# Attention scores as products over half the array's rows, into two banks at once

**Trace summary.** How to read it: one execution, slowest core, us unless ns; L and a number is a source line. 1 busy time by engine, 2 the same in 40 slices (tenths; PEclk the granted TensorE clock), 3 DMA queues, 4 the chain that set the end, 5 groups by cost and what they waited for, 6 DMA issues and landing times.

```text
span 457.6 us, 10520 instructions
## 1 busy us (share of the span) xinstructions
PE 421.7 (92%) x3339; PEld 320.8 (70%) x3339; DVE 332.7 (73%) x1128; ACT 262.4 (57%) x532; POOL 255.8 (56%) x359
## 2 busy tenths in 40 slices
PE   8788989999899999989888649999999999999994
PEld 7556767867677677867655436767676999999761
DVE  6859787999999999989666635554545677776484
ACT  5477877888888889665646213434343444445431
POOL 4676264658787877876746400354546655545241
PEclk9999989999999999999799959999999999999999
DMA  7029999305040302020101562565645888993294
GB/s 224 2 117 368 405 399 372 127 20 172 15 151 21 121 14 89 28 89 28 49 20 43 195 184 88 154 224 164 211 147 200 268 303 306 318 303 123 100 354 116
DMA packets 35591, 75.85 MB, mean 166 GB/s; under 512 B 5264, under 2 KB 19856, under 8 KB 35536
## 3 DMA queue, kind: packets, MB, share of 16 engines
q1 hardware_dynamic: 30336, 65.36, 41.9%
q0 software_dynamic: 4480, 9.48, 5.9%
q10 hardware_dynamic: 720, 0.34, 0.4%
HBM read 42.83 MB, written 32.33 MB: 164 GB/s over the span
## 4 chain that ended last, share of the span: by engine, by line
PE 57%; DVE 18%; POOL 8%; issue 8%; ACT 3%; DMA 2%; SPq 0%; POOLq 0%; ACTq 0%; DVEq 0%
PE bank L1634 23%; PE bank L1650 14%; PE bank L1514 5%; DVE mx L1092 4%; POOL xscr L725 4%; PE bank L1663 2%; PE bank L1538 2%; PE bank L1525 2%; DVE prob L1096 2%; PE bank L1610 2%; ACT xrow L824 2%; DMA xscr<-xrow,rows_to 1%; POOL qexp L667 1%; PE bank L1516 1%; DVE rest L1073 1%
## 5 line engine op out<-in xcount | busy, mean ns | idle before, releaser
L734 POOL DMA_INDIRECT yscr<-yrow,goes x76 | 73.4, 966 | 97.4 <-DVE yrow L1328 82.4
L1314 DVE TENSOR_TENSOR hg<-tg,bank 128x512 f32<-128x512 f32 (+3 forms) x108 | 59.6, 552 | 63.2 <-PE bank L1634 31.4
L1634 PE MATMUL bank<-jhi,wbuf 128*128 128x256 f32 (+1 forms) x336 | 102.2, 362 | 1.4 <-issue 1.4
L1514 PE MATMUL bank<-kquad,qexp 128*128 128x256 f32 x256 | 74.7, 387 | 4.7 <-DVE prob L1096 2.4
L725 POOL DMA_INDIRECT xscr<-xrow,rows_to x64 | 64.2, 1003 | 23.1 <-issue 22.8
L929 ACT ACTIVATE tg<-bank 128x512 f32<-128x512 f32 (+3 forms) x108 | 52.9, 490 | 41.5 <-PE bank L1634 39.1
L1634 PEld LDWEIGHTS bank<-jhi,wbuf 128*128 128x128 f32 x336 | 57.7, 182 | 10.0 <-issue 4.5
L935 ACT COPY ysb<-bank 128x512 f32<-128x512 f32 (+1 forms) x36 | 17.3, 480 | 71.2 <-PE bank L1650 71.2
L1514 PEld LDWEIGHTS bank<-kquad,qexp 128*128 128x128 f32 x256 | 40.7, 193 | 24.4 <-issue 12.8
L1634 PE MATMUL bank<-jlo,wbuf 128*128 128x256 f32 (+1 forms) x168 | 54.7, 325 | 0.0
L1650 PE MATMUL bank<-hg,wdbuf 128*128 128x256 f32 (+1 forms) x168 | 53.6, 455 | 0.0
(11 more groups left out here) (247 smaller groups left out, 786.1 us busy)
## 6 DMA issues: line engine op xcount, KB each, us to landing
wbuf<-wscr SPq DMA_DIRECT2D x28, 704.0 KB, 5.7
xscr<-xrow SPq DMA_DIRECT2D x28, 548.0 KB, 7.7
wdbuf<-in_wd SPq DMA_DIRECT2D x28, 192.0 KB, 3.7
wscr<-wbuf SPq DMA_DIRECT2D x7, 704.0 KB, 3.8
raw<-in_wraw SPq DMA_DIRECT2D x8, 352.0 KB
xbuf<-xscr SPq DMA_DIRECT2D x10, 274.0 KB, 3.8
xbuf<-xscr SPq DMA_DIRECT2D x18, 137.0 KB, 5.0
xg<-in_x SPq DMA_DIRECT2D x8, 256.0 KB, 5.7
```

The costliest lines, as they stand in the source:

```text
L734: gp.indirect_dma_start(out=yscr, out_offset=bass.IndirectOffsetOnAxis(ap=goes[:, r:r + 1].bitcast(U32), axis=0), in_=yrow[:, j % NYR, k], ...
L1314: dve.tensor_tensor(hg[0:w, n % HS, 0:f], tg[0:w, n % 2, 0:f], bank[2 + n % 2][0:w, 0:f], ALU.mult).then_inc(h_ok, 1)
L1514: pe.matmul(dst, qexp[:, bb % NQ, pair], kquad[:, g % 2, :, b * L:(b + 1) * L], start=True, stop=False)
L1634: last = pe.matmul(bank[bk_][0:w, 0:width(i)], wt[:, off + o:off + o + w], xx[:, i % NXS, 0:width(i)], start=k == 0, stop=k == 2)
```

**Old kernel.**

- time, median of 3: 459.21 us (459.13 to 462.52)
- the profiled execution's own time: 459.31 us
- its span in the profile: 457.6 us
- busy: TensorE, VectorE, ScalarE, GpSimd: 421.7, 332.7, 262.4, 255.8 us
- score products (L1514), first and last start: 14.2 and 215.9 us
- the f32 score products' share of the last chain: 5%
- key copies to `kquad` of group 0 (L838): 2.79 us for four
- memset of `kquad[:, 0]` on VectorE (L1025): 1.76 us, from 1.43 us on

**Reference program.**

```python
q = split_heads(queries @ Wq + bq)        # queries = layernorm(x)
k = split_heads(keys @ Wk + bk)           # keys = values = ctx
v = split_heads(values @ Wv + bv)
_, idx = jax.lax.top_k(jnp.linalg.norm(q, axis=-1), U)      # U = 32
...
scores = jnp.einsum('bhud,bhwd->bhuw', q_s, k_s) / jnp.sqrt(jnp.float32(dk))
attn = jax.nn.softmax(scores, axis=-1)
context = jnp.einsum('bhuw,bhwd->bhud', attn, v_s)
...
x = x + jnp.tanh(g_xattn[0]) * (full @ Wo + bo)
...
# then x + tanh(g_ffn) * (shared expert + the top 2 of 7 experts) of layernorm(x)
```

**Change tried.**

`kquad` has two blocks of columns in place of four: quads 0 and 2 in the first, quads 1 and 3 in the second. ScalarE writes each block over all 128 rows in one activation, with a scale that is 1 on the block's rows and 0 elsewhere (`keymask`), and a bias masked in the same way (`keyshift`). The memsets of `kquad` are left out. Each f32 score product becomes two, over rows 0 to 63 and 64 to 127, with half as many columns each, and they write to two different banks; the mask product becomes two as well. One batch thus fills half of banks 0 and 1, the scores wait for the subtraction of the batch just before, and TensorE does them at the end of its step. VectorE reads both banks in one instruction.

```diff
-        bank = [st.enter_context(nc.psum_tensor(f"bank{i}", [P, 512], F32)) for i in range(8)]
+        score = st.enter_context(nc.psum_tensor("score", [P, 2, 512], F32))
+        bank = [score[:, i] for i in range(2)] + \
+               [st.enter_context(nc.psum_tensor(f"bank{i}", [P, 512], F32)) for i in range(2, 8)]
...
-        kquad = sb("kquad", [P, 2, 4, GT])
+        kquad = sb("kquad", [P, 2, 2, GT])
+        keymask = sb("keymask", [P, 2])
+        keyshift = sb("keyshift", [P, 2])
+        more = sb("more", [P, 2 * 2 * NT * D])
...
+            def key_masks():
+                gp.memset(keymask[:], 0.0).then_inc(c_key, 1)
+                gp.wait_ge(c_key, 1)
+                for j in range(4):
+                    gp.memset(keymask[32 * j:32 * j + 32, j % 2:j % 2 + 1], 1.0).then_inc(c_key, 1)
+                gp.wait_ge(c_key, 5)
+                gp.wait_ge(bias_in, 16)
+                gp.tensor_tensor(keyshift[:], keymask[:], bqkv[:, 1:2].broadcast_to([P, 2]), ALU.mult).then_inc(c_key, 1)
...
-            def second_keys():
-                gp.wait_ge(xn_ok, 1)
-                gp.memset(kquad[:, 1], 0.0).then_inc(c_second, 1)
...
             def keys(g, half):
                 act.wait_ge(k_ps, g + 1)
...
-                bk = bank[KEY_BANK.get(g, 6)]
-                for j in (2 * half, 2 * half + 1):
-                    r = slice(32 * j, 32 * j + 32)
-                    act.activation(kquad[r, g % 2, j], bk[r, :], ACT.Identity,
-                                   bias=bqkv[r, 1:2]).then_inc(k_ok, 1)
+                act.wait_ge(c_key, 6)
+                act.activation(kquad[:, g % 2, half], bank[KEY_BANK.get(g, 6)][:], ACT.Identity,
+                               scale=keymask[:, half:half + 1], bias=keyshift[:, half:half + 1]).then_inc(k_ok, 1)
...
             def first_slots():
                 dve.memset(ones[:], 1.0).then_inc(c_warm, 1)
-                dve.memset(kquad[:, 0], 0.0).then_inc(c_zero, 1)
...
             def softmax_shift(bb):
-                sc = bank[bb % 2][:].rearrange("p (n k) -> p n k", n=8)
+                sc = score[:, :, 0:8 * L // 2].rearrange("p t (n k) -> p t n k", n=4)
+                mxs, to = mx[:, bb % 2].rearrange("p (t n) -> p t n", t=2), prob[:, bb % 2].rearrange("p (t n) k -> p t n k", t=2)
                 dve.wait_ge(s_ps, bb + 1)
-                dve.tensor_reduce(mx[:, bb % 2], sc, AX.X, ALU.max).then_inc(mx_ok, 1)
+                dve.tensor_reduce(mxs, sc, AX.X, ALU.max).then_inc(mx_ok, 1)
...
-                if bb >= 2:
-                    pe.wait_ge(sub_ok, bb - 1)
+                if bb >= 1:
+                    pe.wait_ge(sub_ok, bb)
+
                 for pp in range(2):
-                    dst = bank[bb % 2][:].rearrange("p (j x k) -> p j x k", j=4, x=2)[:, :, pp]
+                    dst = score[:, :, 0:8 * L // 2].rearrange("p t (j x k) -> p t j x k", j=2, x=2)[:, :, :, pp]
                     pair = slice(2 * pp, 2 * pp + 2)
-                    pe.matmul(dst, qexp[:, bb % NQ, pair], kquad[:, g % 2, :, b * L:(b + 1) * L],
-                              start=True, stop=False)
-                    i = pe.matmul(dst, quadpick[:, b, pair].rearrange("p a l -> p (a l)"),
-                                  keybias[:, g % 2], start=False, stop=True)
+                    for h in range(2):
+                        r = slice(64 * h, 64 * h + 64)
+                        pe.matmul(dst[:, h], qexp[r, bb % NQ, pair], kquad[r, g % 2, :, b * L:(b + 1) * L],
+                                  start=True, stop=False)
+                    for h in range(2):
+                        i = pe.matmul(dst[:, h], quadpick[:, b, pair].rearrange("p a l -> p (a l)"),
+                                      keybias[:, g % 2, 2 * h:2 * h + 2], start=False, stop=True)
                 i.then_inc(s_ps, 1)
...
             for t in range(FIRST, LAST + 1):
-                for bb in batch_at(t):
-                    scores(bb)
                 for m in quarters_at(t, PROJECT_AFTER):
                     project(m)
...
+                for bb in batch_at(t):
+                    scores(bb)
                 for k in slots_at(t):
                     slot(k)
```

More of the change, by code:

```diff
@@ L258, in gated_block @@
         back = [space.rearrange("p (s k m d) -> p s k m d", k=2, m=NT, d=D)[:, i]
-                for space, n in ((kquad[:].rearrange("p g j t -> p (g j t)"), 4),
+                for space, n in ((kquad[:].rearrange("p g j t -> p (g j t)"), 2), (more[:], 2),
                                  (probT[:].rearrange("p s t -> p (s t)"), 2),
@@ L296, in gated_block @@
         c_half = sem("c_half")
+        c_key = sem("c_key")
         c_warm = sem("c_warm")
@@ L589, in value_masks @@
                 gp.memset(halfmask[64:128, 1:2], 1.0).then_inc(c_half, 1)
-                gp.wait_ge(c_zero, 2)
+                gp.wait_ge(c_zero, 1)
                 gp.memset(vblk[0:64, 0, :, 0, DK:VW], 1.0).then_inc(c_half, 1)
@@ L593, in value_masks @@
                 gp.wait_ge(c_half, 5)
-            def second_keys():
-                gp.wait_ge(xn_ok, 1)
-                gp.memset(kquad[:, 1], 0.0).then_inc(c_second, 1)
             def second_values():
                 gp.memset(vblk[:, 1], 0.0).then_inc(c_second, 1)
-                gp.wait_ge(c_second, 2)
+                gp.wait_ge(c_second, 1)
                 gp.memset(vblk[0:64, 1, :, 0, DK:VW], 1.0).then_inc(c_second, 1)
                 gp.memset(vblk[64:128, 1, :, 1, DK:VW], 1.0).then_inc(c_second, 1)
-                gp.wait_ge(c_second, 4)
+                gp.wait_ge(c_second, 3)
             def route_masks():
@@ L743, in _ @@
             sum_mask()
+            key_masks()
             value_masks()
@@ L754, in _ @@
                     inverse_deviation(g)
-                if t == FIRST:
-                    second_keys()
                 if t == EXPAND_AT + 1:
@@ L874, in spread_values @@
                 elif g == 1:
-                    act.wait_ge(c_second, 4)
+                    act.wait_ge(c_second, 3)
                 v = bank[4 if g == 0 and hv else 5][:].rearrange("p (b d) -> p b d", b=4)
@@ L1095, in softmax_shift @@
                     dve.wait_ge(pT_ps, bb - 1)
-                dve.tensor_tensor(prob[:, bb % 2], sc, mx[:, bb % 2].unsqueeze(2).broadcast_to([P, 8, L]),
+                dve.tensor_tensor(to, sc, mxs.unsqueeze(3).broadcast_to([P, 2, 4, L]),
                                   ALU.subtract).then_inc(sub_ok, 1)
@@ L1468, in lengths @@
                 else:
-                    pe.wait_ge(k_ok, 4 * g + 4)
+                    pe.wait_ge(k_ok, 2 * g + 2)
                 for cs in ((0, 1), (2, 3)):
@@ L1561, in second_transposes @@
                 else:
-                    pe.wait_ge(k_ok, 8)
+                    pe.wait_ge(k_ok, 4)
                 for m in range(NT):
```

**After the run.** Change in run time: +4.5%.

The kernel became slower: 478.69 us against 459.17 us, or 19.5 us by the medians, with a ratio of 1.0447 and a 95% interval of 1.035 to 1.0544. The interval is wide because one of the four runs took 484.07 us and the other three 478.46 to 478.87. The ratios leave out runs in the chip's slower state, so they need not equal the quotient of the medians. The profiled execution after has a span of 477.1 us.

A forecast was written before the change was run, and what follows sets the result against it. The prediction took TensorE and VectorE as nearly full in 64 attention steps, VectorE the next wall: 14 us won at most, less 6 us for the single buffer, gives 8 us and 451 us, range 443 to 463 us.

The forecast's parts named there:

- 14 us won by shorter products: 64 attention steps: shorter TensorE products let a step fall from 3.15 us to no less than 2.93, 14 us at most.
- 6 us lost by the single buffer: Attention steps: scores wait for the subtraction of the batch just before; 6 us taken off the 14.
- The wait costs about 1 us in the steps without other work, 6 us in all.: Attention steps where VectorE has no other work behind the subtraction: it waits about 1 us for new scores; 6 us taken off.
- The products over half the rows save 0.33 us a step.: TensorE's score products: halves run side by side, saving about 0.33 us a step after extra weight loads, some 21 us.
- VectorE is the next wall, 14 us at most.: Attention steps: VectorE, 93% busy with unchanged work, keeps a step from falling much under 2.93 us; 14 us at most.
- A shorter key copy and no memset at the start.: Key copies get shorter on ScalarE; a memset leaves VectorE at the start, where it waits for data anyway; no size given.
- The other side: Attention steps: no gain from halves, single buffer adds about 0.15 us a step, 469 us; slower by over 1% given 0.18.

**Why the prediction was wrong.**

The prediction was 451 us, faster by 8 us, with a range up to 463 us; the kernel took 478.7, slower by 19.5.

**Main cause.** The change put the scores last in TensorE's step, where they had stood first, and with one buffer they wait for VectorE's subtraction of the batch just before. This schedule takes away the lead that let TensorE and VectorE run unevenly. The old kernel with only this schedule and its old products took 474.0 us against 459.0, which is 15 of the 19.5 us. In the change VectorE's idle time before the maximum rose from 1.5 to 25.9 us, and TensorE's before the scores, waiting for the subtraction, from 2.4 to 17.3 us.

The prediction's sum had two terms: 14 us won by shorter products, and 6 us lost by the single buffer. Both failed. The schedule cost 15 us where 6 stood, and in that schedule the new products came out 4.7 us slower than the old ones where 14 us were to be won.

**"The wait costs about 1 us in the steps without other work, 6 us in all."** This step failed first. Every step was costed as if each engine's work were its average, and no row told how many steps are without other work. The steps aren't even: in the kernel after, one step of TensorE has transposes, contexts and queries behind its scores (3.89 us from scores to scores), the one before it 2.6 us of work and then a wait of 0.34 us. Where VectorE could take the scores of two batches one right after the other before, it now finds one batch at most. The period became 3.56 us, though VectorE was busy only 77.1 of 90 us. That the uneven steps are the reason is read from such stretches of the timelines; no run made the steps even.

**The move to the end of the step** was not priced at all. Alone, with two buffers, it cost 10.8 us (469.9 us): the scores come almost one step later, and TensorE waits for the exponential ahead of the transposes. The single buffer cost some 4 us on top of it (474.0 us), but 46 us with the scores left at the head of the step (504.0 us). So the two parts don't add, and the 15 us can't be split between them. With one buffer the head is the worse place, with the new products too: 546.0 us, part of it by a lower clock, against 478.7 at the end.

**"The products over half the rows save 0.33 us a step."** This step failed too. Its mechanism was right: the halves do run side by side. With the mask products put on the same 64 rows (which leaves out a part of the mask), two f32 halves and their two mask products took 0.35 us, where the same columns took 0.54 before. In the change they take 0.64, because the mask products use all 128 rows. Each passage between 64 and 128 rows brings a pause, four a step, and the two mask products then run one after the other, 0.07 us apart. One 64-row product put ahead of the old scores lengthened a step by 0.24 us. The Trainium skill, "TensorEngine Tiling (Array Packing)", Key Properties, says that changing the tiling mode, and not just the tile, drains TensorE; the trace agrees, with 0.64 against 0.35 us. So in place of 0.33 us saved, a step's scores took 0.1 us more (1.18 against 1.08), some 6 us over 64 steps in place of 21 saved.

**What the dearer products cost in the end** is the smaller part: 478.7 us after against 474.0 with the old products in the same schedule. The 4.7 us aren't clear of noise, as the intervals overlap (1.035 to 1.0544 and 1.0288 to 1.0382). How much of them belongs to the products and how much to the rest of the change, the key copies among it, stays open.

**What cheap products would have given** stays open as well. With the scores 0.37 us shorter a step (0.81 in place of 1.18) the kernel took 478.0 us, no gain. But its granted clock fell to 0.87 from 100 to 140 us, where the change had 1.00; in eight steps at full clock it took 26.8 us, the change 29.0 and the kernel before 25.4. An estimate: the 27 us more that its attention steps spent at the lower clock cost 14 us at most, so at full clock it would have taken 464 us or more. By this estimate it would still not be faster than the 459 us before.

**"VectorE is the next wall, 14 us at most."** This wall was never reached: in the kernel after every engine got idler, VectorE too.

**"A shorter key copy and no memset at the start."** True, and no gain is seen from it: two copies take 0.77 us each in place of four of 0.68, and the first scores start at 14.8 us, later than the 14.2 before, since the place in the order puts them behind a key product.

**The other side** was named (TensorE stays at 1.08 us a step, the single buffer costs 0.15 us a step, 469 us). It had the direction right. Measured was 1.18 us for the scores and 0.36 us more a step for all of the change, so 469 us was too low.

**What to carry to other kernels.**

A buffer between two engines that are both over 90% busy isn't there for latency alone: it lets unequal steps average out. Before giving one up for a cheaper product, lay the two engines' work of each single step side by side and sum the larger of the two, not the means. This is advice for a first estimate; no run here tests it. If products over part of the rows are wanted, put every product of the sequence on the same rows, and count the passages between row counts; and when a batch moves by one place in an order, count how many steps its consumers then have.

The change gave up the second buffer because a batch now stands in both banks, half in each, and the free halves were not used for the next batch while VectorE reads. The Trainium skill, "PSUM — Partial Sum Buffer", PSUM bank collisions raise a hardware error, says that two engines on the same bank and quadrant (32 partitions) at once raise an error rather than wait. No run here shows it. Nor was the half-row product tried with two buffers in four banks, so what it is worth with its lead kept isn't known.

**What the runs showed of the hardware beyond what was expected.**

Two f32 products over rows 0 to 63 and 64 to 127, into two banks, overlap: two halves of 128 columns and two mask products on the same rows together repeat every 0.35 to 0.38 us at full clock, and the halves start within 0.01 us of each other, where 256 columns and one mask product over all rows need 0.54.

The passage from 64 rows to 128 and back is dear beside products this short. The change, with two passages a pair, repeats every 0.64 us, and the same products kept on 64 rows every 0.35. The 0.29 us between them are the two passages, with a weight load that isn't hidden, and 0.07 us by which the two mask products on 128 rows start one after the other; on 64 rows they start within 0.01 us.

TensorE's clock followed a shift of its idle time early on. The windows of the kernel before, and then of the kernel after:

```profile
16.00:20.00 4.00, 1.78 (x8) 0.89 (x8) 2.70 (x11) 0.00 (x0) 3.85 (x9) 1.00 0.01 2
20.00:24.00 4.00, 3.05 (x17) 2.03 (x17) 3.83 (x8) 3.03 (x6) 3.96 (x6) 1.00 0.00 0
```

```profile
16.00:20.00 4.00, 0.31 (x3) 0.18 (x2) 2.78 (x11) 0.00 (x0) 3.85 (x9) 0.76 0.01 2
20.00:24.00 4.00, 4.00 (x22) 3.03 (x23) 1.44 (x3) 1.77 (x3) 3.88 (x6) 0.50 0.00 0
```

The score products of the second batch in the kernel before, and then TensorE's rows after:

```profile
17.75 0.70 PE L1514 MATMUL bank<-kquad,qexp 128*128 128x256 f32 x2 [1.41 <-POOL qexp L667]
```

```profile
19.82 1.12 PE L1441 MATMUL bank<-ident,xn 128*128 128x128 f32 x4 [3.69 <-POOL xn L660]
...
21.08 0.80 PE L1521 MATMUL score<-kquad,qexp 64*128 64x128 f32 x4
```

Before, the second batch of scores falls into the gap, TensorE is busy 1.78 of 4 us, and the clock stays at 2.4 GHz. After, this batch stands behind transposes that wait for GpSimd until 19.82 us. TensorE is busy 0.31 of the 4 us, and from 20 to 24 us the clock is 1.2 GHz. The scores start 3.3 us later than before, and those of the third batch 4.3 us later. It is the place that does this: with the scores at the end and both buffers kept, the old kernel had the same 0.50 from 20 to 24 us, and its third batch started at 25.43 us in place of 21.01. So part of the 10.8 us of the place arises here, by the later start and the lower clock together.
